# Cube products as four 64x64 tiles of two batches each, with a whole chunk's operand resident

## The edit

The moving operand holds two batches on each half of the partitions, so that a product has 64 rows, 64 weight columns and 64 moving columns (32 for t2), and one group takes four of them for z1, four for z2 and two for te. xb for a whole chunk is loaded at once, and again for the second chunk. z1 and z2 have four buffers, xe three; DVE makes the corners apart from the products. Two pairs of two PSUM banks take t1, and two pairs take t2 and te side by side; ACT empties t1 of an octet with one copy. x holds one chunk. `gram` moves into the space of flip2 and the staging of the last flips into that of flip1, which adds waits to two loads.

```diff
-RING = 4
+Z_RING, XE_RING = 4, 3
...
+BATCH_COLS = 64
+CHUNK_G = CHUNK_OCTS * OCT
+XB_PARTS = 2
+PART_G = CHUNK_G // XB_PARTS
...
-        x = sb("x", [P, OCTS * OCT, FIELDS])
-        xe = [sb(f"xe{r}", [P, OCT, X_COLS]) for r in range(2)]
-        xb = [sb(f"xb{r}", [P, GROUP_B, OCT, FIELDS]) for r in range(RING)]
-        z1 = [sb(f"z1_{r}", [P, OCT, P]) for r in range(2)]
-        z2 = [sb(f"z2_{r}", [P, OCT, P]) for r in range(2)]
+        x = sb("x", [P, CHUNK_G, FIELDS])
+        xe = [sb(f"xe{r}", [P, OCT, X_COLS]) for r in range(XE_RING)]
+        xb = sb("xb", [P, 2, CHUNK_G, FIELDS])
+        z1 = [sb(f"z1_{r}", [P, OCT, P]) for r in range(Z_RING)]
+        z2 = [sb(f"z2_{r}", [P, OCT, P]) for r in range(Z_RING)]
...
-        gram = sb("gram", [P, 2, GRAM_SLOTS, SIDE_B])
...
+        gram = flip2[:, :, :].rearrange("p s j -> p (s j)").rearrange("p (c k b) -> p c k b", c=2, k=GRAM_SLOTS)
...
-        across_flip_stage = gram[:, :, :, :].rearrange("p c k b -> p (c k) b")\
-            .rearrange("p (s h) n -> p s (h n)", s=PIECES // 2)
...
+        across_flip_stage = flip1[:, 0:HALF, :].rearrange("p (s h) n -> p s (h n)", s=PIECES // 2)
...
-        t1_ps = [ctx.enter_context(nc.psum_tensor(f"t1_ps{k}", [P, 512], F32)) for k in range(3)]
-        t2_ps = [ctx.enter_context(nc.psum_tensor(f"t2_ps{k}", [P, 512], F32)) for k in range(2)]
-        te_ps = ctx.enter_context(nc.psum_tensor("te_ps", [P, 512], F32))
-        acc_ps = [ctx.enter_context(nc.psum_tensor(f"acc_ps{c}", [P, 512], F32)) for c in range(CHUNKS)]
-        staged_ps = [te_ps] + t1_ps + t2_ps + [acc_ps[1]]
-        natural_ps = [acc_ps[1], t1_ps[1], t2_ps[0], t1_ps[2], t1_ps[0], t2_ps[1], te_ps]
+        t1_ps = [ctx.enter_context(nc.psum_tensor(f"t1_ps{k}", [P, 2, 512], F32)) for k in range(2)]
+        side_ps = [ctx.enter_context(nc.psum_tensor(f"side_ps{k}", [P, 2, 512], F32)) for k in range(2)]
+        banks = [ps[:, row, :] for ps in (t1_ps[0], side_ps[0], t1_ps[1], side_ps[1]) for row in range(2)]
+        acc_ps = [side_ps[1][:, 1, :], side_ps[0][:, 1, :]]
+        natural_ps = banks[:-1]
...
+                if n == XB_PARTS:
+                    sp.wait_ge(z2_made, CHUNK_OCTS)
+                    sp.wait_ge(ze_made, CHUNK_OCTS)
+                    sp.wait_ge(xe_copied, CHUNK_OCTS)
...
+                sp.wait_ge(across_flip_stored, 16 * HALVES)
                 sp.dma_start(flip1[:, :, :], d_flip1.rearrange("h r j -> r h j")).then_inc(moved1_loaded, 16)
...
-                if c > 0:
+                if c == 0:
+                    sp.wait_ge(v_added, NATURAL1 + NATURAL2)
+                else:
                     sp.wait_ge(acc_done, c)
...
             load_x(0)
+            load_x(1)
             clear_flips()
-            load_x(1)
             store_near_rows()
...
             load_rows1()
+            for half in range(HALVES):
+                store_across_flips(half)
             load_flips1()
             for half in range(HALVES):
                 store_across(half)
-            for half in range(HALVES):
-                store_across_flips(half)
             store_extra()
             load_rows2()
...
-            for r in range(RING):
-                pool.memset(xb[r][:, :, :, :], 0.0).then_inc(xb_cleared, 1)
-            for o in range(OCTS):
-                r = o % RING
-                cols = slice(o * OCT * FIELDS, (o + 1) * OCT * FIELDS)
-                if o < RING:
-                    pool.wait_ge(xb_cleared, o + 1)
-                else:
-                    pool.wait_ge(te_done, o - RING + 1)
-                for b in range(GROUP_B):
-                    rows = slice(b * DIMS, (b + 1) * DIMS)
-                    pool.dma_start(xb[r][rows, b, :, :].rearrange("p g f -> p (g f)"), x_dims[rows, cols])\
-                        .then_inc(xb_loaded[r], 16)
+            pool.memset(xb[:, :, :, :], 0.0).then_inc(xb_cleared, 1)
+            pool.wait_ge(xb_cleared, 1)
+            for c in range(CHUNKS):
+                if c > 0:
+                    pool.wait_ge(te_done, CHUNK_OCTS * c)
+                    pool.wait_ge(moved2_loaded, 16 * 2)
+                for n in range(XB_PARTS):
+                    first = c * CHUNK_G + n * PART_G
+                    cols = slice(first * FIELDS, (first + PART_G) * FIELDS)
+                    for b in range(GROUP_B):
+                        rows = slice(b * DIMS, (b + 1) * DIMS)
+                        pool.dma_start(xb[rows, b % 2, n * PART_G:(n + 1) * PART_G, :].rearrange("p g f -> p (g f)"),
+                                       x_dims[rows, cols]).then_inc(xb_loaded[n], 16)
...
-                r = o % 2
-                xs = x[:, o * OCT:(o + 1) * OCT, :].rearrange("p g f -> p (g f)")
+                r = o % Z_RING
+                xs = x[:, own_groups(o), :].rearrange("p g f -> p (g f)")
                 if o % PART_OCTS == 0:
                     dve.wait_ge(x_loaded[o // PART_OCTS], 16)
-                if o >= 2:
-                    dve.wait_ge(t1_done, 2 * (o - 1))
-                    dve.wait_ge(t2_done, o - 1)
+                if o >= Z_RING:
+                    dve.wait_ge(t1_done, o - Z_RING + 1)
+                    dve.wait_ge(t2_done, o - Z_RING + 1)
...
+            def corners(o):
+                xs = x[:, own_groups(o), :].rearrange("p g f -> p (g f)")
                 corners = xs.rearrange("p (g n i) -> p g i n", g=OCT, i=4)[:, :, 0:4:3, :]
-                if o >= 2:
-                    dve.wait_ge(te_done, o - 1)
-                dve.tensor_tensor(xe[r][:, :, FIELDS:X_COLS].rearrange("p g (c n) -> p g c n", c=2),
+                if o >= XE_RING:
+                    dve.wait_ge(te_done, o - XE_RING + 1)
...
-            products(0)
-            products(1)
-            for o in range(2, CHUNK_OCTS):
+            for o in range(CHUNK_OCTS):
                 products(o)
+                if o >= Z_RING - XE_RING:
+                    corners(o - Z_RING + XE_RING)
+            for o in range(CHUNK_OCTS - Z_RING + XE_RING, CHUNK_OCTS):
+                corners(o)
             for n in range(NATURAL1 + NATURAL2):
...
+            def by_batch(pair):
+                return pair[:, :, :].rearrange("p q (b n) -> p (q b) n", n=BATCH_COLS)
+
+            def columns(tile, o):
+                at = (o % CHUNK_OCTS) * QUAD_B
+                return tile[:, :, :].rearrange("p k (c b) -> p c k b", c=2)[:, :, :, at:at + QUAD_B]
+
+            def copy_t1(o):
+                act.wait_ge(t1_done, o + 1)
+                if o == 0:
                     act.wait_ge(near_stored, 16 * NEAR_STORES)
-                act.activation(t1[:, :, at:at + QUAD_B], t1_ps[quad % 3][:, :].rearrange("p (b h) -> p h b", h=FIELDS),
-                               ACT.Copy).then_inc(t1_copied, 1)
+                act.activation(columns(t1, o), by_batch(t1_ps[o % 2]).rearrange("p b (c h) -> p c h b", c=2), ACT.Copy)\
+                    .then_inc(t1_copied, 1)
 
             def copy_t2(o):
-                at = (o % CHUNK_OCTS) * QUAD_B
                 act.wait_ge(t2_done, o + 1)
-                target = t2[:, :, :].rearrange("p s (c b) -> p s c b", c=2)[:, :, :, at:at + QUAD_B]
-                act.activation(target, t2_ps[o % 2][:, :].rearrange("p (c b s) -> p s c b", c=2, s=HALF), ACT.Copy)\
-                    .then_inc(t2_copied, 1)
+                act.wait_ge(te_done, o + 1)
+                halves = by_batch(side_ps[o % 2])[:, :, 0:FIELDS].rearrange("p b (c s) -> p c s b", c=2)
+                act.activation(columns(t2, o), halves, ACT.Copy).then_inc(t2_copied, 1)
...
-                act.activation(te[:, :, at:at + QUAD_B], te_ps[:, :].rearrange("p (b h) -> p h b", h=FIELDS),
+                act.activation(te[:, :, at:at + QUAD_B], by_batch(side_ps[o % 2])[:, :, FIELDS:].rearrange("p b h -> p h b"),
...
-                r, rb = o % 2, o % RING
-                pe.wait_ge(xb_loaded[rb], 16 * GROUP_B * (o // RING + 1))
+                z, e, p = o % Z_RING, o % XE_RING, o % 2
+                first = (o % CHUNK_OCTS) * OCT
+                pe.wait_ge(xb_loaded[first // PART_G], 16 * GROUP_B * (o // CHUNK_OCTS + 1))
                 pe.wait_ge(z1_made, Z1_OPS * (o + 1))
-                for side in range(2):
-                    quad = 2 * o + side
-                    if quad >= 3:
-                        pe.wait_ge(t1_copied, quad - 2)
-                    else:
-                        staged_out(t1_ps[quad])
-                    for i in range(QUAD):
-                        g = side * QUAD + i
-                        last = pe.matmul(t1_ps[quad % 3][:, i * P:(i + 1) * P], z1[r][:, g, :], xb[rb][:, :, g, :],
-                                         start=True, stop=True)
-                    last.then_inc(t1_done, 1)
+                if o >= 2:
+                    pe.wait_ge(t1_copied, o - 1)
+                else:
+                    staged_out(4 * o)
+                    staged_out(4 * o + 1)
+
+                def batches(g, row, fields):
```

(143 more changed lines are left out.)

9 lines of the change are left out of this document (5 added, 4 removed).

## What the kernel has to compute

```python
def _L0_rec_ref(inputs, W0, W1):          # inputs (512, 32, 32); W0 (1024, 128); W1 (4096, 128)
    b, n, k = inputs.shape
    x = inputs
    res = []
    for W in (W0, W1):
        prev = x.shape[1]
        z = jnp.einsum('bhd,bmd->bhmd', inputs, x).reshape(b, n * prev, k)
        x = jnp.einsum('bpd,pj->bjd', z, W)
        res.append(x)
    return jnp.sum(jnp.concatenate(res, axis=1), axis=-1)
```

## Where the time went without the edit

| What | Value |
|---|---|
| Time, median of 3 runs | 160.24 us (159.17 to 160.56) |
| Profiled execution, its time / its span | 159.42 us / 157.4 us |
| PE, matmul busy | 152.8 us (97%) |
| DVE busy | 64.3 us (41%) |
| ACT busy | 60.9 us (39%) |
| Granted TensorE clock | 1.00 |
| DMA share, window 30 to 57 us / 87 to 133 us | 0.91 / 0.15 |
| Flip loads into SBUF: issued at | 31.0 us and 56.0 us, 12.9 us median to landing |
| DVE, one octet's five products back to back | 2.71 us (from 76.32 to 79.03 us) |
| DVE, first addition into v1 / into v2 | 61.1 us / 70.3 us |

### Its profile

One profiled execution on the slowest core, in us unless ns is written; L12 is line 12 of the kernel. 1 busy time (PEld: TensorE's weight loads), 2 busy tenths in 40 slices (PEclk: granted clock), 3 DMA queues, 4 the chain that ended last, 5 costly groups with the idle time before them and its releaser, 6 DMA issues.

```text
span 157.4 us, 3234 instructions
## 1 busy us (share of the span) xinstructions
PE 152.8 (97%) x1372; PEld 120.7 (77%) x1372; DVE 64.3 (41%) x125; ACT 60.9 (39%) x109; POOL 36.3 (23%) x77
## 2 busy tenths in 40 slices
PE   6999999999999999999999999999999999999991
PEld 5643444899999995338888889999999988888880
DVE  0827600077777704999970000677777000000000
ACT  3176787666666663010000001776666640000001
POOL 8993000044444444000000000354410000000000
PEclk9999999999999999999999999999999999999999
DMA  4999999789999769998190000031100038628001
GB/s 151 352 332 337 286 229 328 219 321 329 293 294 360 250 199 317 328 428 244 37 363 28 4 0 0 6 107 33 38 30 0 4 58 196 137 83 329 0 0 67
DMA packets 17422, 28.00 MB, mean 178 GB/s; under 512 B 1984, under 2 KB 10432, under 8 KB 16960
## 3 DMA queue, kind: packets, MB, share of 16 engines
q1 hardware_dynamic: 15360, 25.69, 51.4%
q0 software_dynamic: 2048, 2.10, 4.9%
HBM read 17.30 MB, written 10.49 MB: 177 GB/s over the span
## 4 chain that ended last, share of the span: by engine, by line
PE 97%; ACT 0%; POOL 0%; issue 0%; POOLq 0%
PE t_ps L634 20%; PE acc_ps L669 18%; PE t_ps L644 10%; PE te_ps L658 9%; PE acc_ps L673 9%; PE acc_ps L683 4%; PE t_ps L598 3%; PE t_ps L606 3%; PE acc_ps L574 3%; PE t_ps L612 3%; PE t_ps L581 3%; PE t_ps L617 2%; PE acc_ps L680 2%; PE acc_ps L612 1%; PE t_ps L589 1%; PE te_ps L581 1%
## 5 line engine op out<-in xcount | busy, mean ns | idle before, releaser
L333 POOL DMA_DIRECT2D xb<-x_dims x64 | 31.8, 504 | 77.7 <-PE te_ps L658 77.5
L634 PE MATMUL t_ps<-xb,z 128*128 128x128 f32 x256 | 32.6, 281 | 0.0
L491 ACT ACTIVATE t<-t_ps 128x512 f32<-128x512 f32 x32 | 19.1, 598 | 34.3 <-PE t_ps L634 34.2
L634 PEld LDWEIGHTS t_ps<-xb,z 128*128 128x128 f32 x256 | 29.9, 192 | 3.1 <-issue 3.1
L669 PE MATMUL acc_ps<-t,v 128*128 128x256 f32 x128 | 28.2, 381 | 0.0
L400 DVE TENSOR_TENSOR z<-x 128x384 f32<-128x384 f32 x16 | 8.9, 558 | 46.4 <-PE t_ps L646 42.7
L669 PEld LDWEIGHTS acc_ps<-t,v 128*128 128x128 f32 x128 | 24.2, 190 | 4.2 <-issue 1.0
L413 DVE TENSOR_TENSOR z<-x 128x1024 f32<-128x1024 f32 x16 | 19.5, 1217 | 0.0
L644 PE MATMUL t_ps<-xb,z 128*64 128x64 f32 x256 | 18.3, 225 | 0.0
L646 PE MATMUL t_ps<-xb,z 128*64 128x64 f32 x256 | 18.3, 225 | 0.0
L644 PEld LDWEIGHTS t_ps<-xb,z 128*64 128x64 f32 x256 | 16.1, 138 | 1.9
(11 more groups left out here) (72 smaller groups left out, 129.6 us busy)
## 6 DMA issues: line engine op xcount, KB each, us to landing
d_te<-te SPq DMA_DIRECT2D x4, 768.0 KB, 10.4
w_sb<-w SPq DMA_DIRECT2D x8, 256.0 KB, 5.1
xb<-x_dims POOLq DMA_DIRECT2D x64, 32.0 KB, 4.7
x<-x_dims SPq DMA_DIRECT2D x4, 512.0 KB, 8.2
v<-d_row SPq DMA_DIRECT2D x1, 2048.0 KB, 9.4
gram<-d_te SPq DMA_DIRECT2D x2, 1024.0 KB, 5.8
d_row<-te SPq DMA_DIRECT2D x4, 256.0 KB, 3.3
d_flip<-te SPq DMA_DIRECT2D x4, 256.0 KB, 3.2
```

The source lines that it names most:

```text
L333: pool.dma_start(xb[r][rows, b, :, :].rearrange("p g f -> p (g f)"), x_dims[rows, cols])\
L491: act.activation(t1[:, :, at:at + QUAD_B], t1_ps[quad % 3][:, :].rearrange("p (b h) -> p h b", h=FIELDS), ACT.Copy).then_inc(t1_copied, 1)
L634: last = pe.matmul(t1_ps[quad % 3][:, i * P:(i + 1) * P], z1[r][:, g, :], xb[rb][:, :, g, :], start=True, stop=True)
```

## Forecast, written ahead of the run

TensorE bounded the kernel before, at 3.94 us an octet; after the change ScalarE comes level, at 2.45 us. 160.2 - 12 - 10 = 138 us, and a little for a lower clock: 139 us, range 131 to 149.

## Measured

The edit cost 17.4% of the run time.

| | Before | After |
|---|---|---|
| Time, median of 4 runs | 160.3 us (159.17 to 160.56) | 188.1 us (186.83 to 188.48) |
| Profiled execution, its time / its span | 159.42 / 157.4 us | 188.41 / 186.4 us |
| Cubes of the first chunk | 31.3 us (28.7 to 60.0) | 51.7 us (30.7 to 82.4) |
| Natural products and output 0 | 36.7 us | 37.8 us |
| Cubes of the second chunk | 31.3 us (96.7 to 128.0) | 36.8 us (120.2 to 157.0) |

The change made the kernel slower: the ratio is 1.174, with a 95% interval of 1.166 to 1.182. The span grew by 29.0 us: 20.4 in the first chunk's cubes, 5.5 in the second's, 2.0 ahead of the cubes, 1.0 between the chunks, 0.1 behind.

What follows compares the result with a forecast made beforehand.

Steps and rivals of the forecast that it cites:

- 2.0 to 2.5 us an octet: TensorE in the cubes, four tiles together: z1 about 1.0 us, te 0.5 us, z2 between 0.5 and 1.0 us.
- I take 2.45: Cubes: 2.45 us an octet taken, with TensorE at 2.0 to 2.5 us and ScalarE at about 2.4 us when starts overlap.
- The 1 us that the sum gave to a lower clock: Whole kernel: a little added for a lower clock after an idle TensorE, taking 138 us to 139 us.
- as the sum had it: z1 on TensorE: falls from 2.05 us to about 1.0 us an octet if the four tiles run together.
- the upper end given: z2 on TensorE: between 0.5 and 1.0 us an octet, its weights staying as wide.
- ScalarE's wide copy: ScalarE in the cubes: a 1,024-element copy takes about 0.98 us.
- where the sum had 12 each: Cubes of both chunks: 8 x 1.5 = 12 us saved per chunk.
- where the sum had allowed 2: First chunk to start of second cubes: 10 of the 12 us saved are kept, because of the wait for flips.
- The adverse case that was named: Cubes: row halves do not overlap, or TensorE can't issue 160 short passes an octet; kernel ends near 172 us.
- TensorE can't issue 160 short passes: TensorE in the cubes: at 30 ns a pass an octet is 4.8 us and the kernel ends near 172 us.
- row halves that do not overlap: TensorE in the cubes: the two row halves do not run together, one way to a slower kernel.
- the 87 forecast: Start of the second cubes: at about 87 us where it was 96.71 us.

## Afterwards

### Why the prediction was wrong

The prediction was 139 us; the kernel took 188.1 us, 1.174 times the time before (1.166 to 1.182).

**Main cause.** TensorE starves for instructions. The change replaced 64 passes an octet by 160, each with a weight load, so 128 instructions became 320. The trace shows them arriving in blocks of 16.5 KB, about 256 instructions: TensorE executes one in about 2 us and then idles until the next, so that one block follows another every 3.6 to 4.0 us with a quiet DMA. Over the cubes of both chunks that is 33.5 us of idle time (21.3 and 12.2), where the kernel before had none, and every one of these 17 gaps ends 1.2 to 1.6 us after the transfer of a block has ended. When matmuls of the same tiles streamed the same columns in a quarter of the instructions, leaving out three quarters of the products, the kernel took 137.8 us with 1.2 us of such gaps; when dummy products of one weight and one column brought the number back to 320, it took 192.1 us, with 23.9 us of gaps, 126 to 128 passes apart or twice that. Before the change a block lasted two octets, 7.9 us, and arrived in time.

**Why the first chunk lost most.** Its blocks shared the DMA with the rows and flips. The stage took 51.7 us; with those transfers held back until after it, and nothing else changed, 39.8 us, 6 us less idle and 6 us less busy. The lower clock is there too (0.69 of full in that stage, 0.86 with the transfers held back), after gaps of 2.8 to 5.9 us, but TensorE's busy time, 30.4 us, was still under the 31.3 us of before: the excess over the kernel before is idle time.

**The step that failed: "2.0 to 2.5 us an octet" and "I take 2.45".** It summed what the engines execute and had no term for bringing the instructions. At 160 passes an octet, and 127 from one gap to the next, the steps of 3.6 to 4.0 us make that term alone 4.5 to 5.0 us with a quiet DMA, above the 3.94 us of before. The chunks took 4.6 us an octet (the second) and 6.5 (the first). The 1 us that the sum gave to a lower clock was small too, but where blocks set the pace the clock hardly showed: from 148.6 to 156.1 us, at 0.50, one block still followed another every 3.8 to 3.9 us.

**What was right about the engines, and what was luck.** The four tiles run together: 64 passes of z1 took 0.93 to 1.0 us, as the sum had it, and z2 stayed at about 0.9 us, near the upper end given: its weights stayed as wide. ScalarE's wide copy took 1.03 us for 0.98. With the instructions cut to a quarter, ScalarE was the busiest and the kernel took 137.8 us, close to the 139, but that agreement is partly luck. An octet took 2.05 to 2.1 us and not 2.45, so the two stages fell by 14.9 and 14.3 us where the sum had 12 each; and 7.5 us were lost outside them, 1.6 ahead of the cubes and 5.9 between the chunks, where the sum had allowed 2.

**The adverse case that was named.** "TensorE can't issue 160 short passes" pointed at the right engine with the wrong price. At 30 ns a pass it gave 172 us (160.2 and 16 octets of 4.8 for 3.94 us make 174); passes started about 15 ns apart, dummies 8.7 ns. It is not the issue that was slow, but the supply behind it, and its time depended on what else the DMA moved, so the kernel came out 16 us later still. The other half of that case, row halves that do not overlap, did not happen. The chance of 0.07 for slower was too small for a change that multiplied the instructions of the bounding engine by 2.5.

**The flips.** The prediction feared that output 0 would wait for the second load of flips. In the changed kernel nothing did: the additions into v began at 84.4 us, when the first natural products came. With a quarter of the instructions, where the first cubes end at 46.7 us, TensorE waited for other things between the chunks:

```profile
PE side_ps L721 <- DMA w_sb<-d_te: 2.3, 1, 2.3
PE t_ps L634 <- DVE v L455: 1.7, 1, 1.7
```

The 1.7 us are additions that waited for the first load of flips, the 2.3 us are te on its way through DRAM; the v2 part of the output followed the v1 part without a gap. The second cubes began there at 89.4 us, near the 87 forecast.

### What to carry to other kernels

Beside each engine's time, count the instructions of a stage on the engine that bounds it, weight loads and the two passes of float32 included, and compare the time in which it executes 256 of them with the pace at which blocks come: here one in about 3.7 us with a quiet DMA and in 5.2 us on average at a DMA share of 0.70. Smaller tiles buy fewer columns with more instructions, so first let one matmul do more columns or find a form with fewer weight loads. A gap named "issue" in the middle of a run of matmuls, at equal steps of passes, with one lonely transfer of instructions at each step, was this limit's mark here.

### What the runs showed of the hardware

- The larger of weight columns and moving columns set the price of a short pass. In the kernel before, z1 passes of 128 weight columns took 124 ns with 128 moving columns, and 116 ns when cut to 64; pairs of z2 passes of 64 weight columns, cut from 64 to 32 moving columns, stayed at 58 to 59 ns. But te passes of 48 weight columns, cut from 128 to 64 moving columns, fell from 54 to 28 ns (16 in 0.87 us, 32 in 0.91). Cutting every cube matmul in two made that kernel 1.270 times as long (1.264 to 1.275), with no gap at all.
- A pass with one weight and one moving column took 8.7 ns, two tiles of rows and two of columns in turn.
- With a quiet DMA the supply of instructions made one block of about 256 available every 3.6 to 4.0 us: 1.1 to 1.7 us from TensorE's start on a block to the start of the next block's transfer, 0.9 to 1.2 us for the transfer, and 1.3 to 1.6 us from its end to TensorE's next start. Under the rows and flips the first part grew to as much as 5.3 us. What fills the first and the last part isn't shown.
- The clock can stay at its lower level under a busy TensorE. With z1 in tiles of 64x128, it was 0.50 from 42.7 to 76.7 us with TensorE busy all 34.0 us, after one gap of 1.9 us; in the second chunk the same products, with no gap over 0.4 us, kept 1.00. What lets it rise again was not tried.
